# The sums of a group in two halves, with a slot of other work between them

### Which function is being tuned?

```python
n = 40                                   # r_inputs: (2048, 40, 64) float32, param: (64, 780, 64)
rowidx, colidx = _pair_indices(n)        # the 780 pairs i < j
p = inputs[:, rowidx]
q = inputs[:, colidx]
out = jnp.einsum('bie,fie,bif->bi', p, param, q)   # (2048, 780)
return out[:, None, :]
```

### What does the change do?

The four tiles of a group are summed two and two. The order of TensorE's program has the first half (`sums`) where the whole group stood, then one slot, then the second half (`rest`), into the same position of PSUM; the accumulation starts in the first half and stops in the second. The ring's places are counted without the second halves. Only the second half signals that the sums are done, and ScalarE's copy moves behind the reductions of the slot between the halves. The sums behind the last slot have nothing between their halves. TensorE's loop now walks the order step by step.

```diff
--- before.py
+++ after.py
@@ -125,19 +125,28 @@
 
 def pe_order():
 
+
     out, g = [], 0
     for v in range(FIRST_SLOT[-1]):
         out.append(("slot", v))
-        if g < NGROUPS and v >= LAST_SLOT[SUMMED[g * TILES + TILES - 1]] + LAG:
+        if out[-2:-1] and out[-2][0] == "sums":
+            out.append(("rest", g))
+            g += 1
+        elif g < NGROUPS and v >= LAST_SLOT[SUMMED[g * TILES + TILES - 1]] + LAG:
             out.append(("sums", g))
-            g += 1
-    return out + [("sums", h) for h in range(g, NGROUPS)]
+    if out[-1][0] == "sums":
+        out.append(("rest", g))
+        g += 1
+    return out + [(half, h) for h in range(g, NGROUPS) for half in ("sums", "rest")]
 
 
 ORDER = pe_order()
-SLOT_AT = [p for p, (what, _) in enumerate(ORDER) if what == "slot"]
-SUMS_AT = [p for p, (what, _) in enumerate(ORDER) if what == "sums"]
-SUMS_SLOT = [sum(what == "slot" for what, _ in ORDER[:p]) for p in SUMS_AT]
+
+RING_ORDER = [step for step in ORDER if step[0] != "rest"]
+SLOT_AT = [p for p, (what, _) in enumerate(RING_ORDER) if what == "slot"]
+SUMS_AT = [p for p, (what, _) in enumerate(RING_ORDER) if what == "sums"]
+SUMS_SLOT = [sum(what == "slot" for what, _ in ORDER[:p]) for p, (what, _) in enumerate(ORDER) if what == "rest"]
+TILE_OF = [j for j in range(len(ALL)) for _ in range(NSLOT[j])]
 
 
 def edge_no(n, m):
@@ -242,7 +251,7 @@
         def _(pe):
             def wait_position_free(p):
                 if p >= RING:
-                    what, i = ORDER[p - RING]
+                    what, i = RING_ORDER[p - RING]
                     if what == "sums":
                         pe.wait_ge(sums_out, i + 1)
                     elif i in SPILLED_SLOTS:
@@ -291,23 +300,25 @@
                         pe.wait_ge(spill_prod_ready, SPILLS[j] + 1)
                 pe.wait_ge(fold_ready, FOLDS[tiles[-1] + 1])
 
-            def sums(g):
-                tiles = SUMMED[g * TILES:(g + 1) * TILES]
-                wait_position_free(SUMS_AT[g])
+            def sums(g, s):
+
+                tiles = SUMMED[g * TILES + 2 * s:g * TILES + 2 * s + 2]
+                if s == 0:
+                    wait_position_free(SUMS_AT[g])
                 if g < NGROUPS - 1:
                     wait_summands(tiles)
                 for i, j in enumerate(tiles):
                     if g == NGROUPS - 1:
                         wait_summands([j])
-                    s = i // 2
                     pick = pick4 if KIND[j] == "fold" else pick2
                     for u in range(2):
-                        q = 2 * (i % 2) + u
+                        q = 2 * i + u
                         for h in range(2):
                             rows = slice(64 * h, 64 * h + 64)
                             mm = pe.matmul(ps_sums(g)[32 * q:32 * q + 32, h, :], pick[rows, 32 - 2 * s:64 - 2 * s],
-                                           low_of(j)[rows, u, :], start=s == 0, stop=s == TILES // 2 - 1)
-                mm.then_inc(sums_done, 1)
+                                           low_of(j)[rows, u, :], start=s == 0, stop=s == 1)
+                if s == 1:
+                    mm.then_inc(sums_done, 1)
 
             def wait_moving(ch, pair):
                 n = pair_no(ch, pair)
@@ -318,24 +329,21 @@
                 pe.matmul(ps[:, RING - 1, 1, 0:256], zeros[:, :], zeros[:, 0:1].broadcast_to([P, 256]),
                           start=True, stop=True)
             pe.wait_ge(const_ready, 6)
-            g = 0
             seen = set()
-            for j, (ch, tile) in enumerate(ALL):
+            for what, k in ORDER:
+                if what != "slot":
+                    sums(k, 0 if what == "sums" else 1)
+                    continue
+                j = TILE_OF[k]
+                ch, tile = ALL[j]
                 for pair in pairs_of(tile):
                     if (ch, pair) not in seen:
                         wait_moving(ch, pair)
                     seen.add((ch, pair))
-                for v in range(FIRST_SLOT[j], FIRST_SLOT[j + 1]):
-                    if tile[0] == "batch":
-                        batch_slot(v, ch, tile[1], tile[2])
-                    else:
-                        slot(v, ch, W_NO[j] + v - FIRST_SLOT[j], pairs_of(tile))
-                    if g < NGROUPS and SUMS_AT[g] == SLOT_AT[v] + 1:
-                        sums(g)
-                        g += 1
-            while g < NGROUPS:
-                sums(g)
-                g += 1
+                if tile[0] == "batch":
+                    batch_slot(k, ch, tile[1], tile[2])
+                else:
+                    slot(k, ch, W_NO[j] + k - FIRST_SLOT[j], pairs_of(tile))
 
         @block.vector
         def _(dve):
@@ -433,16 +441,16 @@
             act.dma_start(moving[:, 0, :], xv[0, PAIRS[0]]).then_inc(moving_ready[0], 16)
             act.dma_start(mult[:, 0, 1, :], xm[0, 0, :, 1, :]).then_inc(mult_ready[0], 16)
             edge = 0
-            for p, (what, k) in enumerate(ORDER):
-                if what == "sums":
-                    if p == SLOT_AT[-1] + 1:
+            for what, k in ORDER:
+                if what == "rest":
+                    if SUMS_SLOT[k] == FIRST_SLOT[-1]:
                         while edge < 16 * len(BATCH_TILES):
                             reduce_edge(edge // 16, edge % 16)
                             edge += 1
                     out_sums(k)
-                elif k in SPILLED_SLOTS:
+                elif what == "slot" and k in SPILLED_SLOTS:
                     spill_slot(SPILLED_SLOTS.index(k))
-                if what != "sums":
+                if what == "slot":
                     for _ in range(REDUCE):
                         if edge < 16 * len(BATCH_TILES) and LAST_SLOT[BATCH_TILES[edge // 16]] + BEHIND <= k:
                             reduce_edge(edge // 16, edge % 16)
@@ -540,7 +548,7 @@
                             load_w(ch, n // GROUP)
                 if kind == "own":
                     load_own(ch, a, b)
-            while SUMS_AT[g] < SLOT_AT[-1]:
+            while SUMS_SLOT[g] < FIRST_SLOT[-1]:
                 store_sums(g)
                 g += 1
             while n_b < CHUNKS * len(BATCH_PAIRS):
```

### Where does the old version spend its time?

One profiled execution on the slowest core, in us unless ns is written; L12 is line 12 of the kernel. 1 busy time (PEld: TensorE's weight loads), 2 busy tenths in 40 slices (PEclk: granted clock), 3 DMA queues, 4 the chain that ended last, 5 costly groups with the idle time before them and its releaser, 6 DMA issues.

```text
span 860.4 us, 38584 instructions
## 1 busy us (share of the span) xinstructions
PE 850.4 (99%) x15208; PEld 282.7 (33%) x15208; DVE 822.2 (96%) x731; ACT 751.0 (87%) x5264; POOL 794.8 (92%) x342
## 2 busy tenths in 40 slices
PE   8999999999999999999999999999999999999997
PEld 3333333334333333333233333333333333333332
DVE  7999999999999999999899999999999999999996
ACT  2999999998489999999758999999966999998995
POOL 5999999989999999999999989898999999989996
PEclk9999999999999999999999999999999999999999
DMA  9854564569555557557936655645994666544612
GB/s 346 310 197 148 180 223 166 188 235 329 204 182 197 174 165 239 180 170 246 344 131 207 214 189 171 231 136 168 314 306 147 196 201 213 186 161 160 223 62 94
DMA packets 69734, 174.99 MB, mean 203 GB/s; under 512 B 12849, under 2 KB 13105, under 8 KB 69553
## 3 DMA queue, kind: packets, MB, share of 16 engines
q1 hardware_dynamic: 69264, 172.00, 58.6%
q10 hardware_dynamic: 288, 0.52, 0.2%
HBM read 126.62 MB, written 45.88 MB: 200 GB/s over the span
## 4 chain that ended last, share of the span: by engine, by line
PE 96%; DVE 1%; POOL 1%; issue 1%; POOLq 0%; ACT 0%; DVEq 0%
PE ps L270 61%; PE ps L308 18%; PE ps L282 16%; POOL low L405 1%; DVE low L360 1%; DVE high L360 1%; PE ps L318 0%; POOLq L164 0%; DVE bprod L360 0%; ACT o_blk L420 0%; DVE zeros L342 0%; DVEq L359 0%
## 5 line engine op out<-in xcount | busy, mean ns | idle before, releaser
L405 POOL TENSOR_TENSOR low<-low,high 128x1024 f32<-128x1024 f32 x280 | 661.5, 2386 | 59.2 <-DVE high L360 59.0
L431 ACT ACTIVATE bprod<-bprod 128x64 f32<-128x64 f32 x2560 | 612.8, 248 | 0.0
L270 PE MATMUL ps<-moving,wT 64*32 64x512 f32 x9920 | 587.1, 591 | 2.3 <-DMA wT<-w 0.8
L431 ACT ACTIVATION_READ_ACCUMULATOR bprod<-bprod 128x1 f32 x2560 | 498.7, 195 | 0.0
L360 DVE TENSOR_TENSOR low<-ps,mult 128x1024 f32<-128x1024 f32 x280 | 339.8, 1214 | 18.0 <-PE ps L270 18.0
L360 DVE TENSOR_TENSOR high<-ps,mult 128x1024 f32<-128x1024 f32 x280 | 339.6, 1213 | 5.7 <-PE ps L270 5.7
L270 PEld LDWEIGHTS ps<-moving,wT 64*32 64x32 f32 x9920 | 185.7, 106 | 360.6 <-issue 210.9
L360 DVE TENSOR_TENSOR bprod<-ps,x_nat 128x1024 f32<-128x1024 f32 x160 | 194.2, 1214 | 6.8 <-PE ps L282 6.7
L282 PE MATMUL ps<-wB,moving 64*32 64x512 f32 x2560 | 173.1, 591 | 0.3
L308 PE MATMUL ps<-low,pick 64*32 64x512 f32 x2720 | 166.4, 593 | 2.2 <-POOL low L405 0.8
L420 ACT ACTIVATE o_blk<-ps 128x1024 f32<-128x1024 f32 x85 | 86.9, 1023 | 77.4 <-PE ps L308 76.9
(11 more groups left out here) (6 smaller groups left out, 0.6 us busy)
## 6 DMA issues: line engine op xcount, KB each, us to landing
out<-o_blk SPq DMA_DIRECT2D x85, 512.0 KB, 5.2
wT<-w SPq DMA_DIRECT2D x123, 320.0 KB, 5.3
xo<-xd SPq DMA_DIRECT2D x60, 512.0 KB, 6.2
moving<-xv SPq DMA_DIRECT2D x79, 256.0 KB, 6.6
mult<-xm SPq DMA_DIRECT2D x35, 512.0 KB, 7.0
wB<-wb SPq DMA_DIRECT2D x40, 256.0 KB, 2.9
x_nat<-xn SPq DMA_DIRECT2D x16, 256.0 KB, 6.4
out_b<-b_out SPq DMA_DIRECT2D x40, 32.0 KB, 3.7
```

The source lines that it names most:

```text
L270: mm = pe.matmul(ps_slot(v)[c:c + 32, u, :], wT[rows, g % WSLOTS, col:col + 32], moving_of(ch, pairs[u])[rows, :], start=True, stop=True)
L405: pool.tensor_tensor(low_of(j), low_of(j), high[:, FOLDS[j] % HIGH, :, :], ALU.add).then_inc(fold_ready, 1)
L431: act.activation(products, products, ACT.Copy, accum_out=b_out[:, n % 2, b, e:e + 1]).then_inc(reduced, 1)
```

### How fast was the old version?

| | before |
|---|---|
| time, median of 3 runs | 862.56 us (862.48 to 863.67) |
| profiled execution | 862.32 us, its span 860.4 us |
| TensorE (PE) busy | 850.4 us (99%), granted clock 0.999 |
| VectorE (DVE) busy | 822.2 us (96%), 722 products |
| GpSimd (POOL) busy | 794.8 us (92%) |
| ScalarE (ACT) busy | 751.0 us (87%) |
| copies of the sums, ACT line 420 | 85, mean 1023 ns; 54 waited for the sums, 76.9 us |
| DVE idle until a slot was done | 30.4 us in 45 places |
| chain that ended last | PE 96% |

### Faster or slower?

The edit hardly moved the run time (+0.37%).

The changed kernel takes 865.62 us (median of 6 runs, 864.94 to 867.48) against 862.52 us before; the ratio is 1.0037, with a 95% interval of 1.0024 to 1.0050. It is slower by about 3.1 us where 5 us less were forecast.

The account below looks back on a forecast made before the run. VectorE and TensorE were taken to bound the kernel by turns. From 862.52 us, 6 to 9 us gained in VectorE's gaps, less 1 to 4 us for the copy, gave 857.5 us, range 851 to 863.

Parts of the forecast that it names:

- The change puts the first slot 0.87 us earlier and leaves the second where it was.: At the slots behind a group's sums: the first starts 0.87 us earlier, the second does not move.
- A gap gives back at most about 0.27 us, and 25 to 35 of 45 gaps are useful: 6 to 9 us in all.: In VectorE's 45 idle gaps, 30.4 us in all: at most 0.27 us back from each useful one, 6 to 9 us.
- The copy has two slots instead of three; 1 to 4 us back.: At the sums' position: two slots (1.72 us) must cover ScalarE's 1.02 us copy; longer waits cost 1 to 4 us.
- The strongest way to the slower side: ScalarE busy at 31 of 85 groups, stalling TensorE 0.4 us each: 12 us lost, about 867 us; slower 0.16.
- The start and the tail of 20 us stay.: At the kernel's beginning and end: the start and the tail of 20 us stay as they were.

### Why was the prediction wrong?

The main cause of the slower time is a wait that the prediction left out. The slot between the halves (the middle slot) must take the next position of the ring, and when all four are in use VectorE frees one only every 1.13 us. The whole sums last 1.74 us and hide that; a half lasts 0.87 us, and TensorE stands 0.26 us ahead of the middle slot. With only those 30 groups in halves that have a spilled slot second to fifth behind the sums, the kernel was 4.8 us slower than before, though in its trace nothing waited for the copy of the sums; the middle slot waited in 29 of the 30 groups, 7.8 us in all.

- **"The change puts the first slot 0.87 us earlier and leaves the second where it was."** This is the step that failed. It holds in the group near 408 us that it was read from, where the middle slot's position had been a spilled slot's. In 44 of 83 groups (not the same 44 as in the next point) the middle slot started over 0.95 us after the half, most often 1.13, and the second slot came as much later than before, some 0.26 us. That is just the 0.27 us which a gap was to give back.
- **"A gap gives back at most about 0.27 us, and 25 to 35 of 45 gaps are useful: 6 to 9 us in all."** The mechanism and the number of places were right, the sum was too high, and the places that lose were left out. Of VectorE's 45 gaps, 29 (18.4 us) stood at the first slot behind the sums, all of them in the 44 groups that have no spilled slot among the five behind. In the changed kernel 12.7 us are left there, and with only these groups in halves the kernel was 2.6 us faster (ratio 0.9970). Nine gaps (4.8 us) stood at the second slot behind the sums, where the first is a spilled one. The prediction gave these nothing; they grew to 7.5 us, since the second slot is the one that came late. In the whole change VectorE's idle time went only from 30.4 to 29.4 us, and another 3.3 us were lost in steps between products that are a little longer than 1.13 us and carry no idle mark.
- **What was left out: where TensorE's time counts.** A spilled slot takes TensorE 0.86 us and gives VectorE no product. Ahead of one TensorE sets the pace, and a wait of 0.26 us put in just before it reaches VectorE. With the 44 groups alone in halves TensorE had 4.2 us of waits at the middle slot and 5.5 us for the copy, and the kernel still gained; with the 30 alone, 7.8 us of the first kind cost 4.8 us.
- **"The copy has two slots instead of three; 1 to 4 us back."** The mechanism was right, and the size is in the range, at its low end, where it could be isolated. The worst cases are the nine groups whose middle slot is a spilled one: a spill copy and four reductions stand ahead of the copy of the sums, and TensorE waits about 0.7 us each time. These nine groups alone in halves made the kernel 3.8 us slower than before; with the copy moved ahead of the reductions, which took away all 6.2 us of waits for it, 2.5 us slower. So about 1.3 us are the copy's, though the intervals of the two runs overlap; the 2.5 us left stand beside 2.5 us of waits at the middle slot, which that run kept. In the kernel before, its sums in one piece, a copy started one slot late cost 9.6 us by itself, so this wait can be dear; but 9.1 us of them were lost in these same nine groups, and in the 44 groups 4.1 us of waits for the copy cost 0.5 us. What it costs in the other groups of the change was not isolated further.
- **The strongest way to the slower side** was named as the late copy, stalling TensorE in 31 groups, at 867 us. The direction came true and the time is 1.4 us from it. TensorE did wait 11.7 us for the copy, in 24 groups, close to the 12 us named; but where the cost of these waits could be isolated it was about 1.3 us, and the larger part of the loss has another mechanism. That the time came near is luck.
- **"The start and the tail of 20 us stay."** They did stay, but the tail is shorter than was taken: in the kernel before the last slot's matmuls end at 851.0 us and not near 840, which leaves 9.4 us behind them.

The shares do not simply add: the 44 groups gave 2.6 us, the 30 took 4.8 and the nine 3.8, which would be 6.0 us slower, and the whole change is 3.1 us slower. With all but the nine in halves the time was that of before (863.82 us, ratio 1.0006). A gain in one group fills up the ring ahead of the next, so what a group costs depends on its neighbours; how much of it is that and how much the uncertainty of about 1 us in each run stays open.

### What carries over to other kernels?

Before a long step of one engine is cut up to feed another sooner, set each piece against the pitch at which the other frees its buffers: a piece of 0.87 us against a pitch of 1.13 us turned a hidden wait into one of 0.26 us. Check the mechanism in several places of the trace that differ in what lies around them, not in the one that shows the largest gap; here the change paid in 44 of 83 groups (2.6 us faster with these alone) and cost in the others. Before a gap is counted as useful, look at which slot it stands at: nine of the 45 stood at a slot that the change moves later. And check the name on a wait against distances: in the changed kernel nine of the ten waits of VectorE that the trace put down to ScalarE's reductions (8.4 us) were waits for TensorE, by the distance from slot to product, 1.27 to 1.29 us. When a buffer stays open longer, count what else its reader has in line: a spill copy and four reductions made the copy of the sums about 1 us late.

### What did the runs show of the hardware?

The sums of one tile (8 rows in the records, on 64 of the 128 output rows) took 1.06 us, hardly less than the 1.09 us of two tiles that fill all 128 rows. Cutting a group into three tiles and one made the kernel 12.5 us slower, and one and three 53 us, with the same number of matmuls in all three kernels; the time of PE's weight loads went from 294.6 us in the changed kernel to 401.4 us in the run with three and one, with the same 15208 loads. The Trainium skill, page "TensorE: Matmul & The Clock Gate", section "Part 3: Packing small matmuls — row/col tiling", says that matmuls at different tile positions of the array run at the same time; the two durations agree. The same section says that matmuls start and end strictly in program order. In the run with one tile first, rows of a slot (409.18 and 409.61 us) start ahead of rows of the three tiles' sums (409.21 and 409.64 us) that come before them in the program, so here the recorded starts are not in that order, and the measurement decides.
